# The first sequence's key half moved into the gated experts, the last experts' first products into the last feed-forward

## Chip, cores and metric

The kernel runs on one core of a Trainium2 chip. The metric is the device time of one execution in microseconds (us). Engine names in the rows: PE is TensorE, DVE is VectorE, ACT is ScalarE, POOL is GpSimd, SP is the engine that issues most DMAs.

## The reference

Input is x of shape (8, 512, 128): eight sequences of 512 tokens. Four layers follow one another, each computed on x and added to it after a normalization of its output:

1. attention over blocks of 128 tokens, 16 heads of 8;
2. gated experts: a shared expert and 8 experts of width 64, `silu(x Wg) * (x Wu) Wd`, weighed by the two largest router probabilities;
3. a recurrence layer: normalize, mix with the token before, `k`, `v`, `r` by 128x128 matrices, then over time

```
p = max(pp, u + k);  y = (exp(pp-p) * aa + exp(u+k-p) * v) / (exp(pp-p) * bb + exp(u+k-p))
p2 = max(pp + w, k); aa, bb, pp = exp(pp+w-p2)*aa + exp(k-p2)*v, exp(pp+w-p2)*bb + exp(k-p2), p2
```

 then `sigmoid(r) * y` by Wo, and a feed-forward of width 512 with squared relu and its own gate;
4. 15 experts of width 128 with relu, and a shared one, weighed by the three largest router probabilities, as `relu(x W1 + b1) W2 + b2`.

Tokens of one sequence depend on one another only within it. All eight sequences go through each layer.

## The kernel before

All five engines have an instruction stream written out by hand; semaphores join them. x stays on chip. Each layer is a function that returns one stream per engine, and the streams of the four layers are put one after the other, so an engine goes on to the next layer as soon as its own stream allows. Within a layer a body per sequence `b` is software-pipelined: pieces of the neighbouring sequences stand inside it. The order in each stream is the order of the calls in the source. A wait for a semaphore blocks everything behind it on that engine.

**Gated experts** (`swiglu_experts_layer`). A body has five steps: the shared expert, then four pairs of experts. In step i TensorE makes the gate and up products (6 matmuls of 512 columns, L908 to L910) and then the down product of two steps earlier (L1167); ScalarE makes tanh (L1099); VectorE makes two multiplications (`hide`, L1206 and L1216); GpSimd multiplies by the coefficients (`weigh`, L1057). VectorE also routes the next sequence and takes the output's moments (`out_moments`, step 3), GpSimd raises the variance to the power -1/2 (`take_power`, L118 and L121), ScalarE applies it (`out_apply`), GpSimd adds to x.

**RwkvFront** normalizes x twice for the recurrence: `take_moments` (VectorE, L67 to L109), `take_power` (GpSimd), `apply_x` (ScalarE), `second_variance` (VectorE, L1722 to L1726), `second_power` (GpSimd, L1737), `scale_xs` (ScalarE, L1748), `move_x` (TensorE, four transposes, L1760), `move_xT` (ScalarE, L1753). Before the change sequence 0 goes through it in the experts' last body (b = 7).

**Recurrence** (`rwkv_layer`). The key half of a sequence is what `k` alone gives: `project_k` (TensorE), `scan_top` (VectorE, the running maximum, L2110), `subtract_top` (L2115), two `clip` (L2120), two `distance` and four `exponent` (ScalarE), the scan of the denominator (L2125), `past(b, 0)` (GpSimd). The rest needs v and r: `enter_v`, the scan of the numerator, `now_v` (L2128 to L2133), `past(b, 1)`, `output` (reciprocal L2137, L2140, L2144), `project_x1` (L2034), `add_x1` (L2152). Before the change all of it, for sequence 0, stands at the head of the layer. The feed-forward `ffn(b)` has four chunks f of 128: a product (L2060), relu and square on ScalarE, a second product two chunks later (L2065).

**Last experts** (`relu_experts_layer`). Sixteen steps for a sequence: first product (3 matmuls, four banks in turn), `weigh` on VectorE (L1589, L1594), relu and rounding on ScalarE, the rest of the rounding `take_low` on VectorE (even steps) and GpSimd (odd steps, L1374), second product four steps later (3 matmuls, L1511). VectorE's weigh needs the coefficients, spread over the partitions by DMA in groups of five experts into slots (`spread`); they go ScalarE `move_coef` (L942), DRAM (`keep`), slot. The third group of sequence 0 may be loaded only when the recurrence layer's last sum with x is done (`before.last_add`, L1919), since its slot lies where that layer's tiles are. `second_low` (L961) is the rounding rest of the whole second weight, 128x2048 on GpSimd.

## Time and profile before

| | us |
|---|---|
| median of 3 runs | 852.6 (851.83 to 853.53) |
| the profiled execution, its own time | 849.89 |
| its span, first to last instruction | 848.2 |
| busy: PE, DVE, ACT, POOL | 699.9, 674.8, 471.7, 460.6 |
| mean granted TensorE clock | 0.929 of 2.4 GHz |

The gated experts end at about 416 us of the span, the recurrence layer runs from there to about 622, and the last experts fill the rest. A timeline row gives the start, the duration, engine and line, the tile written and the tiles read, and in brackets how long the engine stood idle before it and who released it. A row of windows gives busy time of each engine in a stretch. PEclk is the granted TensorE clock as a share of 2.4 GHz.

### The profile page before, as it was taken

Reading aid. Unit: us, or ns where it says so; the run is one execution under the profiler, and the core shown is the slowest. Engines: PE = TensorE matmul, PEld = TensorE weight load, DVE = VectorE, ACT = ScalarE, POOL = GpSimd, SP = SyncE. Lnnn points to the kernel's source line nnn. Section 1 sums busy time; section 2 is a strip of 40 time slices with the busy share of each in tenths; the row PEclk is TensorE's granted clock in tenths of the full one; section 3 lists DMA queues with packets and bytes.
Section 4 is the critical chain, followed back from the end, with each engine's and each line's share of the span. In section 5 each row is a group of like instructions: output and inputs, shape, how many; then the busy total and the mean of one; then the engine's idle time right before and its main releaser. Section 6 shows DMA issues by size and latency. Waiting matters only on the chain.

```text
span 848.2 us, 16110 instructions
## 1 busy us (share of the span) xinstructions
PE 699.9 (83%) x5728; PEld 522.5 (62%) x5728; DVE 674.8 (80%) x1807; ACT 471.7 (56%) x938; POOL 460.6 (54%) x485
## 2 busy tenths in 40 slices
PE   3878899879777788888848897887469999999996
PEld 1456677656656667777525565554457778777774
DVE  5547787866784797888788989998858998989876
ACT  4434655545455345444626667765366667776674
POOL 7524565545475366565654454553445565665554
PEclk9679999999997889999979989998789999999998
DMA  5423532382100112111100000000034345435350
GB/s 149 94 41 74 112 63 55 83 166 62 31 5 5 48 51 82 71 52 63 39 1 0 1 1 1 1 0 1 0 127 161 126 163 200 133 134 194 141 200 25
DMA packets 42288, 62.73 MB, mean 74 GB/s; under 512 B 8088, under 2 KB 33832, under 8 KB 39136
## 3 DMA queue, kind: packets, MB, share of 16 engines
q1 hardware_dynamic: 31088, 57.69, 23.0%
q10 hardware_dynamic: 11120, 4.03, 2.4%
q8 instruction: 45, 0.74, 0.4%
q14 instruction: 35, 0.29, 0.1%
...
## 4 chain that ended last, share of the span: by engine, by line
PE 34%; DVE 25%; POOL 13%; issue 11%; DMA 7%; ACT 7%; SPq 2%; ACTq 0%; POOLq 0%; DVEq 0%
DMA at_q_rows<-at_max_partsT 6%; PE bank L1511 6%; POOL re_weighed_low L1374 4%; PE bank L908 3%; PE bank L910 2%; PE bank L909 2%; PE bank L540 2%; DVE sw_gated L1206 2%; PE bank L2048 2%; PE bank L556 2%; PE bank L509 2%; PE bank L514 2%; SPq L256 2%; PE bank L489 2%; DVE sw_hidden L1216 2%
## 5 line engine op out<-in xcount | busy, mean ns | idle before, releaser
L297 POOL TENSOR_SCALAR_AFFINE_SELECT at_probs<-at_probs 128x512 f32<-128x512 f32 x128 | 81.1, 636 | 112.3 <-ACT at_probs L405 111.4
L649 DVE TENSOR_REDUCE at_neg_max<-bank 128x4 f32<-128x512 f32 x128 | 85.8, 685 | 59.7 <-PE bank L514 58.4
L1374 POOL TENSOR_TENSOR re_weighed_low<-re_weighed,re_weighed_high 128x512 fp32r<-128x512 f32 x63 | 85.0, 1349 | 84.0 <-ACT re_weighed_high L1440 73.9
L405 ACT ACTIVATE at_probs<-bank 128x512 f32<-128x512 f32 x128 | 75.9, 595 | 89.9 <-PE bank L540 87.9
L1594 DVE SCALAR_TENSOR_TENSOR re_weighed<-bank,b,re_coefs 128x512 f32<-128x512 f32 x120 | 87.7, 743 | 15.8 <-PE bank L910 13.4
L1440 ACT ACTIVATE re_weighed_high<-re_weighed 128x512 fp32r<-128x512 f32 x128 | 77.6, 627 | 18.9 <-DVE re_weighed L1594 9.0
L1435 ACT ACTIVATE re_weighed<-re_weighed 128x512 f32<-128x512 f32 x64 | 40.3, 629 | 46.7 <-DVE re_weighed L1594 46.7
L1057 POOL TENSOR_TENSOR sw_weighed<-sw_hidden,sw_coefs 128x512 f32<-128x512 f32 x32 | 41.2, 1287 | 45.0 <-DVE sw_hidden L1216 44.8
L540 PE MATMUL bank<-at_q_rows,at_k_rows 128*128 128x128 bf16 x512 | 51.0, 226 | 15.2 <-DMA at_q_rows<-at_max_partsT 13.2
L1370 DVE SCALAR_TENSOR_TENSOR re_weighed_low<-re_weighed,re_weighed_high 128x512 fp32r<-128x512 f32 x64 | 61.2, 956 | 0.0
L509 PE MATMUL bank<-at_mask,ident_bf 128*128 128x512 bf16 x128 | 51.9, 406 | 10.4 <-DVE at_neg_max L649 10.4
L908 PE MATMUL bank<-rer_x_high,high_w 128*128 128x512 f32 x128 | 57.1, 446 | 0.0
L1511 PE MATMUL bank<-re_weighed_high,re_high_w 128*128 128x512 f32 x127 | 50.8, 400 | 5.5 <-DVE re_weighed_low L1370 5.4
L514 PEld LDWEIGHTS bank<-at_k_rows,at_q_rows 96*128 96x128 bf16 x512 | 42.1, 102 | 17.9 <-issue 4.3
L514 PE MATMUL bank<-at_k_rows,at_q_rows 96*128 96x128 bf16 x512 | 52.7, 228 | 0.0
L540 PEld LDWEIGHTS bank<-at_q_rows,at_k_rows 128*128 128x128 bf16 x512 | 33.5, 100 | 29.2 <-DMA at_q_rows<-at_max_partsT 14.9
L910 PE MATMUL bank<-rer_x_low,high_w 128*128 128x512 f32 x128 | 50.9, 397 | 0.0
L909 PE MATMUL bank<-rer_x_high,low_w 128*128 128x512 f32 x128 | 50.7, 396 | 0.0
L1511 PE MATMUL bank<-re_weighed_high,re_low_w 128*128 128x512 f32 x127 | 50.3, 396 | 0.0
L1511 PE MATMUL bank<-re_weighed_low,re_high_w 128*128 128x512 f32 x127 | 50.1, 394 | 0.0
L1099 ACT ACTIVATE sw_tanh_gate<-bank 128x512 f32<-128x512 f32 x40 | 24.0, 603 | 43.2 <-PE bank L910 42.8
L556 PE MATMUL bank<-at_probs,at_v_wide 128*32 128x128 f32 x1024 | 43.4, 290 | 4.4 <-POOL at_probs L297 4.4
...
## 6 DMA issues: line engine op xcount, KB each, us to landing
re_coefs<-rer_coefs_kept SPq DMA_DIRECT2D x24, 1280.0 KB, 6.9
...
```

Source lines behind the costliest of these rows:

```text
L297: pool.affine_select(out=slot, in_=slot, compare_op=ALU.is_ge, fill=0.0, base=0, pattern=[[0, GROUP], [1, P]], channel_multiplier=-1)\
L405: act.activation(probs[:, n % PROBS, :], key_bank[u % 2][:, :], ACT.Exp, scale=SCALE)\
L509: pe.matmul(bank[:, :], ident_bf[:, :], mask[:, :].rearrange("p (a k) -> p a k", a=1).to_broadcast([P, GROUP, P]), start=True, stop=False, ...
L514: mm = pe.matmul(tile_of(bank, j), q_rows[p][0:MAX_ROW, h, t * P:(t + 1) * P], k_rows[p][0:MAX_ROW, h, t * P:(t + 1) * P], start=False, st ...
L540: mm = pe.matmul(tile_of(key_bank[u % 2], j), k_rows[p][:, h, t * P:(t + 1) * P], q_rows[p][:, h, t * P:(t + 1) * P], start=True, stop=True)
L649: dve.tensor_reduce(neg_max[:, t, g * GROUP:(g + 1) * GROUP], score_bank[u % 2][:, :].rearrange("p (j k) -> p j k", k=P), AX.X, ALU.max, n ...
L908: pe.matmul(out, high, self.x_high[p][:, :], start=True, stop=False)
L910: return pe.matmul(out, high, self.x_low[p][:, :], start=False, stop=True)
L1374: low = engine.tensor_tensor(weighed_low[:, s, :], weighed[:, i % HIDDEN, :], weighed_high[:, s, :].bitcast(FP32), ALU.subtract)
L1440: act.activation(weighed_high[:, i % PARTS, :], weighed[:, i % HIDDEN, :], ACT.Relu).then_inc(high_done, 1)
L1511: mm = pe.matmul(sum_bank[p][:, :], weight["w2"][:, i, :], h[:, s, :], start=False, stop=(i == STEPS - 1 and j == 2), skip_group_check=True)
L1594: dve.scalar_tensor_tensor(out=u, in0=z, scalar=w["b1"][:, i:i + 1], in1=coef_slots[slot][:, (i - 1) % GROUP, :], op0=ALU.add, op1=ALU.mult)\
```

## The change

Nothing is computed differently; the instructions stay but for where they stand. At the start of the recurrence layer:

- sequence 0 goes through RwkvFront one body earlier (b = 6 instead of 7, its moments in b = 5), by way of bank 7 instead of bank 0, and sequence 1 through most of it in b = 7;
- the key half of sequence 0 is spread over the experts' last body: `first_k` after step 0, `first_top` after step 1, `first_diff` after step 2, `first_distances` at step 3, `first_exponents` and `first_denom` at step 4, `first_past` behind GpSimd's last weigh and ahead of its sum of sequence 6 with x;
- at the head of the layer v is projected, then the experts' last down products, then r; `output(0)` comes ahead of `take_moments(2)`.

At its end:

- `move_parts(0)`, the transposes of the router's coefficients, goes from ahead of the last feed-forward to behind its second product, and the first two of the last experts' first products stand inside that feed-forward; `weigh` of step 0 stands ahead of the gated sum `add_ffn`;
- `second_low` goes ahead of the sum of sequence 6 with x on GpSimd;
- the normalization of the recurrence layer's last output goes into the last experts' first sequence: moments after step 3 (VectorE), power at step 3 (GpSimd), apply at step 5 (ScalarE, from step 3).

```diff
         def body(b, p):
-            last = b == SEQS - 1
-            if last:
+            last, before_last = b == SEQS - 1, b == SEQS - 2
+            if before_last:
                 next_front.norm.take_power(pool, 0)
                 next_front.second_power(pool, 0, first=True)
             weigh(b, 1)
...
             if last:
                 next_front.norm.take_power(pool, 1)
+                next_front.second_power(pool, 1)
...
             weigh(b, 4)
+            if last:
+                next_stage().first_past(pool)
...
-                if last and i == 2:
+                if before_last and i == 2:
                     next_front.apply_x(act, 0)
                     next_front.scale_xs(act, 0, first=True)
+                if before_last and i == 3:
+                    act.wait_ge(next_front.weights_loaded, next_front.weights_count)
+                    next_front.move_xT(act, 0, banks[7])
+                if last and i == 0:
+                    next_stage().first_decay(act)
+                if last and i == 2:
+                    next_front.apply_x(act, 1)
                 if last and i == 3:
-                    act.wait_ge(next_front.weights_loaded, next_front.weights_count)
-                    next_front.move_xT(act, 0)
+                    next_stage().first_distances(act)
+                if last and i == 4:
+                    next_stage().first_exponents(act)
...
-                if last and i == 3:
-                    next_front.move_x(pe, 0)
+                if before_last and i == 3:
+                    next_front.move_x(pe, 0, banks[7])
+                if last and i == 0:
+                    next_stage().first_k(pe)
...
-                if last and i == 0:
+                if before_last and i == 0:
                     next_front.second_variance(dve, 0)
+                if before_last and i == 3:
+                    next_stage().first_fill(dve)
+                if before_last and i == 4:
+                    next_front.take_moments(dve, 1)
+                if b == SEQS - 3 and i == 4:
+                    next_front.take_moments(dve, 0)
                 if last and i == 1:
-                    next_front.take_moments(dve, 1)
-                if b == SEQS - 2 and i == 4:
-                    next_front.take_moments(dve, 0)
+                    next_stage().first_top(dve)
+                if last and i == 2:
+                    next_front.second_variance(dve, 1)
+                    next_stage().first_diff(dve)
+                if last and i == 4:
+                    next_stage().first_denom(dve)
...
+                if first and i == 3:
+                    before.last_power(pool)
...
-                if first and i == 3:
+                if first and i == 5:
                     before.last_apply(act)
...
+    EARLY = 2
+    def first_products(pe, i):
+        if i == 0:
+            pe.wait_ge(weights_loaded, weights_count)
+            pe.wait_ge(front.filled, 3)
+            pe.wait_ge(low_bits_done, 1)
+        first_product_of(pe, 0, 0, i, True)
...
-                weigh(b, i, first)
+                if not first or i >= 1:
+                    weigh(dve, b, i, first)
+                if first and i == 3:
+                    before.last_moments(dve)
...
-    def move_xT(self, act, b):
+    def move_xT(self, act, b, bank=None):
+        bank = self.bank if bank is None else bank
         act.wait_ge(self.xT_moved, b + 1)
-        act.activation(self.xnT[:, 1:1 + TOK], self.bank[:, :], ACT.Identity, scale=self.w["g1"][:, :],
+        act.activation(self.xnT[:, 1:1 + TOK], bank[:, :], ACT.Identity, scale=self.w["g1"][:, :],
...
-        first.second_power(pool, 1)
-        past(0, 0)
-        past(0, 1)
+        past(pool, 0, 1)
         before.last_power(pool)
         before.last_add(pool)
...
+        next_stage().second_low(pool)
         add(SEQS - 2)
-        next_stage().second_low(pool)
+    def last_power(pool):
         norm_3.take_power(pool, SEQS - 1)
...
+    def first_decay(act):
+        act.wait_ge(weights_loaded, weights_count)
+        act.activation(exp_decay[:, :], w["decay"][:, :], ACT.Exp).then_inc(decay_done, 1)
+    def first_distances(act):
+        act.wait_ge(decay_done, 3)
+        distance(act, 0, 0)
+        distance(act, 0, 1)
+        exponent(act, 0, 0)
+        exponent(act, 0, 1)
+    def first_exponents(act):
+        exponent(act, 0, 2)
+        exponent(act, 0, 3)
...
-        act.wait_ge(weights_loaded, weights_count)
-        act.activation(exp_decay[:, :], w["decay"][:, :], ACT.Exp).then_inc(decay_done, 1)
-        first.apply_x(act, 1)
         first.scale_xs(act, 1)
-        act.wait_ge(decay_done, 3)
-        distance(0, 0)
-        distance(0, 1)
-        for n in range(4):
-            exponent(0, n)
...
+    def first_k(pe):
+        pe.wait_ge(shares_done, SHARES)
+        pe.wait_ge(weights_loaded, weights_count)
+        pe.wait_ge(filled, 4)
+        project_k(pe, 0)
...
+                        if b == SEQS - 1:
+                            if f == 2:
+                                r.move_parts(pe, 0)
+                            next_stage().first_products(pe, f - 2)
...
-            if after == 0:
-                r.move_parts(pe, 0)
...
-        pe.wait_ge(shares_done, SHARES)
-        pe.wait_ge(weights_loaded, weights_count)
-        pe.wait_ge(filled, 5)
-        project_k(0)
         pe.wait_ge(before.hidden_done, before.hiddens)
-        project_vr(0)
+        project(pe, 0, "wv", v_bank)
         before.last_down(pe)
+        project(pe, 0, "wr", r_bank)
         first.move_x(pe, 1)
         pe.wait_ge(diff_done, 1)
-        project_k(1)
+        project_k(pe, 1)
+        pe.wait_ge(filled, 5)
         project_x1(0)
...
+    def first_fill(dve):
+        for col, value in ((xnT, 0.0), (top, START), (numer, 0.0), (denom, 0.0)):
+            dve.memset(col[:, 0:1], value).then_inc(filled, 1)
+    def first_top(dve):
+        dve.wait_ge(filled, 4)
+        dve.wait_ge(decay_done, 1)
+        dve.tensor_scalar(decay[:, :], exp_decay[:, :], -1.0, None, ALU.mult).then_inc(decay_done, 1)
+        dve.wait_ge(weights_loaded, weights_count)
+        dve.tensor_scalar(minus_first[:, :], w["first"][:, :], -1.0, None, ALU.mult).then_inc(decay_done, 1)
+        dve.wait_ge(decay_done, 2)
+        scan_top(dve, 0)
+    def first_diff(dve):
+        subtract_top(dve, 0)
+        clip(dve, 0, 0)
+        clip(dve, 0, 1)
+    def first_denom(dve):
+        scan_denom(dve, 0)
...
             if after == 0:
                 r.choose(dve, 0)
+                next_stage().first_weigh(dve)
...
-        for col, value in ((xnT, 0.0), (xn2T, 0.0), (top, START), (numer, 0.0), (denom, 0.0)):
-            dve.memset(col[:, 0:1], value).then_inc(filled, 1)
-        dve.wait_ge(filled, 5)
-        dve.wait_ge(decay_done, 1)
-        dve.tensor_scalar(decay[:, :], exp_decay[:, :], -1.0, None, ALU.mult).then_inc(decay_done, 1)
-        dve.wait_ge(weights_loaded, weights_count)
-        dve.tensor_scalar(minus_first[:, :], w["first"][:, :], -1.0, None, ALU.mult).then_inc(decay_done, 1)
-        dve.wait_ge(first.rstd_2_done, 1)
-        first.second_variance(dve, 1)
-        dve.wait_ge(decay_done, 2)
-        scan_top(0)
-        subtract_top(0)
-        for n in range(2):
-            clip(0, n)
+        dve.memset(xn2T[:, 0:1], 0.0).then_inc(filled, 1)
         recurrence(0)
         before.last_moments(dve)
+        output(0)
         first.take_moments(dve, 2)
-        output(0)
         moments_1(0)
         for b in range(SEQS):
             body(b)
-        moments_3(SEQS - 1)
+    def last_moments(dve):
+        dve.wait_ge(out3_done, 2 * SEQS)
+        norm_3.take_moments(dve, SEQS - 1, lambda t: out3[(SEQS - 1) % 2][:, t, :])
```

`weigh`, `first_product_of`, `distance`, `exponent`, `past`, `project`, `scan_top`, `subtract_top`, `clip` and `scan_denom` are the former inner functions, now called with their engine; in `relu_experts_layer` the first two `first_product_of` and the first `weigh` are left out of the body of sequence 0, and `first_weigh` is that `weigh`.

VectorE in the experts' last body (b = 7), before, from the end of the moments of sequence 1 on (`rf_norm`) over `hide` of steps 2 and 3:

```order
L74 TENSOR_SCALAR rf_norm_var_eps<-rf_norm_moments 128x4 [waits rf_norm_taken]
L109 TENSOR_SCALAR rf_norm_minus_mean<-rf_norm_moments 128x4
L1206 SCALAR_TENSOR_TENSOR sw_gated<-sw_tanh_gate,bank 128x512 [waits sw_tanh_done]
L1216 SCALAR_TENSOR_TENSOR sw_hidden<-sw_gated,bank 128x512 [waits sw_weighed_done,sw_gated_done]
L1206 SCALAR_TENSOR_TENSOR sw_gated<-sw_tanh_gate,bank 128x512 [waits sw_tanh_done]
L1216 SCALAR_TENSOR_TENSOR sw_hidden<-sw_gated,bank 128x512 [waits sw_weighed_done,sw_gated_done]
```

The same place now, from `first_top` on:

```order
L2194 TENSOR_SCALAR rk_minus_first<-rwkv_first 128x1 [waits weights_1a]
L2167 SCALAR_TENSOR_TENSOR rk_top<-rk_decay,bank 128x512 [waits rk_kvr_done,rk_decay_done]
L1224 SCALAR_TENSOR_TENSOR sw_gated<-sw_tanh_gate,bank 128x512 [waits sw_tanh_done]
L1234 SCALAR_TENSOR_TENSOR sw_hidden<-sw_gated,bank 128x512 [waits sw_weighed_done,sw_gated_done]
L1764 TENSOR_TENSOR rf_var_100<-rf_norm_rstd 128x4 [waits rf_norm_rstd_done]
L1766 TENSOR_TENSOR rf_var_100<-rf_var_100,rf_norm_moments 128x4 [waits rf_var_2_done]
L1768 TENSOR_SCALAR rf_var_100<-rf_var_100 128x4 [waits rf_var_2_done]
L2172 TENSOR_TENSOR rk_diff<-bank,rk_top 128x512 [waits rk_top_done]
L2177 TENSOR_SCALAR rk_args<-rk_diff,rk_exp_decay 128x512 [waits rk_diff_done] x2
L1224 SCALAR_TENSOR_TENSOR sw_gated<-sw_tanh_gate,bank 128x512 [waits sw_tanh_done]
L1234 SCALAR_TENSOR_TENSOR sw_hidden<-sw_gated,bank 128x512 [waits sw_weighed_done,sw_gated_done]
```

The scan of the maximum, the second variance (`rf_var_100`), the difference and the two clips stand between the `hide` pairs of steps 1, 2 and 3. The moments of sequence 1 are gone to the body before.

TensorE in the recurrence layer's last feed-forward, before. bank 4 and 3 take its first products, bank 5 the second, `rer_coef_126` are the router's coefficients, bank 7 takes the first of the last experts' first products:

```order
L935 MATMUL bank0<-ident,rer_coef_126 15x128 [waits rer_top_done]
L935 MATMUL bank0<-ident,rer_coef_126 15x128 x3
L2060 MATMUL bank4<-rk_xk2_215,rwkv_wk_ffn 128x512 [waits rk_mixed2]
L2060 MATMUL bank3<-rk_xk2_215,rwkv_wk_ffn 128x512
L2060 MATMUL bank4<-rk_xk2_215,rwkv_wk_ffn 128x512 [waits rk_relu_done]
L2065 MATMUL bank5<-rwkv_wv_ffn,rk_square_217 128x128 [waits rk_square_done]
L2065 MATMUL bank5<-rwkv_wv_ffn,rk_square_217 128x128 x3
L2060 MATMUL bank3<-rk_xk2_215,rwkv_wk_ffn 128x512 [waits rk_relu_done]
...
L2065 MATMUL bank5<-rwkv_wv_ffn,rk_square_217 128x128 x3
L908 MATMUL bank7<-rer_x_high0_112,high_w1_91 128x512 [waits low2_done,rer_x_low_done,re_filled,weights_1f]
L909 MATMUL bank7<-rer_x_high0_112,low_w1_92 128x512
L910 MATMUL bank7<-rer_x_low0_114,high_w1_91 128x512
```

Now:

```order
L2123 MATMUL bank4<-rk_xk2_215,rwkv_wk_ffn 128x512 [waits rk_mixed2]
L2123 MATMUL bank3<-rk_xk2_215,rwkv_wk_ffn 128x512
L935 MATMUL bank0<-ident,rer_coef_126 15x128 [waits rer_top_done]
L935 MATMUL bank0<-ident,rer_coef_126 15x128 x3
L908 MATMUL bank7<-rer_x_high0_112,high_w1_91 128x512 [waits low2_done,rer_x_low_done,re_filled,weights_1f]
L909 MATMUL bank7<-rer_x_high0_112,low_w1_92 128x512
L910 MATMUL bank7<-rer_x_low0_114,high_w1_91 128x512
L2123 MATMUL bank4<-rk_xk2_215,rwkv_wk_ffn 128x512 [waits rk_relu_done]
L2128 MATMUL bank5<-rwkv_wv_ffn,rk_square_217 128x128 [waits rk_square_done]
L2128 MATMUL bank5<-rwkv_wv_ffn,rk_square_217 128x128 x3
L908 MATMUL bank1<-rer_x_high0_112,high_w1_91 128x512
L909 MATMUL bank1<-rer_x_high0_112,low_w1_92 128x512
```

The coefficient transposes stand behind two feed-forward products, and a first product of the last experts (`high_w1_91`) between the second chunk and the third; the next one, into bank 1, begins with the last row shown but one.

GpSimd at the end of the recurrence layer, before (`rk_norm` is the normalization of its output, `re_low_w_225` the rest of the second weight, L1374 the last experts' odd steps):

```order
L121 TENSOR_TENSOR rk_norm_shift<-rk_norm_minus_mean,rk_norm_rstd 128x4 [waits rk_norm_3_rstd_done]
L1879 TENSOR_TENSOR x_tokens<-x_tokens,rk_yn 128x512 [waits rk_yn_done] x2
L961 TENSOR_TENSOR re_low_w_225<-w,re_high_w_224 128x2048 [waits high2_done]
L118 TENSOR_TENSOR rk_norm_rstd<-rk_norm_var_eps,minus_half 128x4 [waits rk_yn_done,rk_norm_3_var_done]
L121 TENSOR_TENSOR rk_norm_shift<-rk_norm_minus_mean,rk_norm_rstd 128x4 [waits rk_norm_3_rstd_done]
L1374 TENSOR_TENSOR re_weighed_low<-re_weighed,re_weighed_high 128x512 [waits re_high_done] x2
```

Now (L1926 is the sum with x, L1401 the odd steps):

```order
L1926 TENSOR_TENSOR x_tokens<-x_tokens,rk_yn 128x512 [waits rk_yn_done]
L961 TENSOR_TENSOR re_low_w_225<-w,re_high_w_224 128x2048 [waits high2_done]
L1926 TENSOR_TENSOR x_tokens<-x_tokens,rk_yn 128x512 [waits rk_yn_done]
L1401 TENSOR_TENSOR re_weighed_low<-re_weighed,re_weighed_high 128x512 [waits re_high_done] x2
L869 TENSOR_TENSOR rer_x_low_115<-rer_xnT,rer_x_high_113 128x512 [waits rer_xnT_done]
L118 TENSOR_TENSOR rk_norm_rstd<-rk_norm_var_eps,minus_half 128x4 [waits rk_yn_done,rk_norm_3_var_done]
L121 TENSOR_TENSOR rk_norm_shift<-rk_norm_minus_mean,rk_norm_rstd 128x4 [waits rk_norm_3_rstd_done]
```

The weight's rest has gone ahead of one sum with x, and the power of the last output behind two odd steps and the split of the next x.

## Rows read from the trace of the kernel before

**Rows 1.** Windows: busy us of each engine by stretch, then PEclk, DMA share, GB/s.
```profile
383.64:399.10 15.46, 13.94 (x87) 11.76 (x87) 12.71 (x41) 7.53 (x17) 8.86 (x8) 1.00 0.22 71
...
399.10:415.77 16.67, 12.98 (x74) 10.61 (x74) 14.29 (x60) 7.76 (x18) 13.38 (x15) 1.00 0.21 64
...
415.77:438.99 23.22, 13.44 (x45) 7.95 (x46) 16.68 (x41) 10.48 (x25) 13.47 (x13) 0.75 0.00 1
...
630.00:636.00 6.00, 5.54 (x16) 4.13 (x17) 3.74 (x14) 5.05 (x11) 1.63 (x1) 0.55 0.00 0
```

**Rows 2.** Timeline, VectorE, last expert body: start, us, line, tiles, idle before.
```profile
409.14 0.67 DVE L1206 SCALAR_TENSOR_TENSOR sw_gated<-sw_tanh_gate,bank 128x512 f32<-128x512 f32 x1
...
411.22 0.69 DVE L1206 SCALAR_TENSOR_TENSOR sw_gated<-sw_tanh_gate,bank 128x512 f32<-128x512 f32 x1 [0.69 <-ACT sw_tanh_gate L1099]
...
415.08 0.69 DVE L1216 SCALAR_TENSOR_TENSOR sw_hidden<-sw_gated,bank 128x512 f32<-128x512 f32 x1
```

**Rows 3.** Timeline, GpSimd, last expert body.
```profile
410.61 1.29 POOL L1057 TENSOR_TENSOR sw_weighed<-sw_hidden,sw_coefs 128x512 f32<-128x512 f32 x1 [1.49 <-DVE sw_hidden L1216]
...
411.86 1.01 POOL L118 TENSOR_TENSOR rf_norm_rstd<-rf_norm_var_eps,minus_half 128x4 f32<-128x4 f32 x1
```

**Rows 4.** Timeline, TensorE, start of the recurrence layer.
```profile
416.14 1.26 PE L2017 MATMUL bank<-rf_xnT,share_wk 128*128 128x512 f32 x2 [2.77 <-DVE rk_denom L2219]
...
417.20 1.91 PE L2018 MATMUL bank<-rf_xnT,share_wk 128*128 128x512 f32 x2
...
436.81 2.07 PE L2034 MATMUL bank<-rwkv_wo,rk_gated 128*128 128x128 f32 x8 [8.45 <-DVE rk_gated L2144]
```

**Rows 5.** Timeline, VectorE, start of the recurrence layer.
```profile
419.21 1.22 DVE L2110 TENSOR_TENSOR_SCAN rk_top<-rk_decay,bank 128x512 f32<-128x512 f32 x1
...
420.47 0.69 DVE L2115 TENSOR_TENSOR rk_diff<-bank,rk_top 128x512 f32<-128x512 f32 x1
...
425.03 0.66 DVE L2128 TENSOR_TENSOR rk_enter_v<-rk_exps,bank 128x512 f32<-128x512 f32 x1
...
428.11 0.88 DVE L67 BATCH_NORM_STATS2 sw_norm_out_stats<-bank 128x6 f32<-128x128 f32 x4
...
429.90 0.86 DVE L67 BATCH_NORM_STATS2 rf_norm_stats<-x_tokens 128x6 f32<-128x128 f32 x4
...
431.38 3.34 DVE L2137 RECIPROCAL rk_sum_inv<-rk_sum 128x512 f32<-128x512 f32 x1
...
436.07 0.69 DVE L2144 SCALAR_TENSOR_TENSOR rk_gated<-rk_tanh_r,rk_wkv 128x512 f32<-128x512 f32 x1
```

**Rows 6.** Timeline, TensorE, last feed-forward and first expert sequence after it.
```profile
613.53 0.61 PE L935 MATMUL bank<-ident,rer_coef 128*15 128x128 f32 x4 [1.88 <-DVE rer_coef L929]
...
652.17 0.50 PE L1511 MATMUL bank<-re_weighed_high,re_high_w 128*128 128x512 f32 x1
```

**Rows 7.** Timeline, ScalarE, last feed-forward.
```profile
617.35 0.57 ACT L942 ACTIVATE rer_coefT<-bank 15x512 f32<-15x512 f32 x1
```

**Rows 8.** Page, part 6: coefficient loads, issue to landing.
```profile
re_coefs<-rer_coefs_kept SPq DMA_DIRECT2D x24, 1280.0 KB, 6.9
```

**Rows 9.** Timeline, VectorE, start of the last layer.
```profile
622.18 1.48 DVE L2172 SCALAR_TENSOR_TENSOR rk_out<-rk_kv_gated,rk_x 128x512 f32<-128x512 f32 x1
...
625.01 3.03 DVE L74 TENSOR_SCALAR rk_norm_var_eps<-rk_norm_moments 128x4 f32<-128x4 f32 x1
...
628.69 0.73 DVE L1594 SCALAR_TENSOR_TENSOR re_weighed<-bank,b,re_coefs 128x512 f32<-128x512 f32 x1
...
636.25 0.75 DVE L1594 SCALAR_TENSOR_TENSOR re_weighed<-bank,b,re_coefs 128x512 f32<-128x512 f32 x1 [1.65 <-PE bank L910]
...
650.11 1.41 DVE L1594 SCALAR_TENSOR_TENSOR re_weighed<-bank,b,re_coefs 128x512 f32<-128x512 f32 x2 [1.97 <-DMA re_coefs<-rer_coefs_kept]
```

**Rows 10.** Timeline, GpSimd, start of the last layer.
```profile
623.06 4.96 POOL L961 TENSOR_TENSOR re_low_w<-w,re_high_w 128x2048 fp32r<-128x2048 f32 x1
...
642.39 1.74 POOL L1919 TENSOR_TENSOR x_tokens<-x_tokens,rk_yn 128x512 f32<-128x512 f32 x1
```

196 lines of the change are left out of this document (104 added, 92 removed).

## The prediction

> **What bounds the kernel now.** I read the windows first, then the chain of waits, then the timeline of each engine around the two ends of the recurrence layer. The windows show where the span is not full. An expert body takes 15.46 us; the last one, which also prepares sequence 0, takes 16.67, and TensorE is busy 12.98 of it. The head of the recurrence layer, from the last `hide` to the first sum with Wo's product, takes 23.22 us with TensorE at 13.44, VectorE at 16.68, and a granted clock of 0.75 [rows 1]. There no engine is full: one sequence's chain of dependent steps runs alone. It is mostly VectorE's: scan of the maximum at 419.21, difference, the scans, normalizations, reciprocal, `gated` at 436.07 [rows 5]. TensorE waits 8.45 us for `gated` [rows 4]. From there on the sequences follow at a steady beat, so what `gated(0)` gains the layer gains.
>
> The other end is a gap too. VectorE's row at 625.01, a 128x4 operation, takes 3.03 us, to 628.04, and `weigh` of the first expert comes at 628.69 [rows 9]. GpSimd runs the weight's rest from 623.06 to 628.02 [rows 10]: the small row ends when that one does. After it TensorE is at half clock (0.55 over 630 to 636 [rows 1]), and `weigh` 4 at 636.25 waits 1.65 us for its product. At 650.11 `weigh` 11 waits 1.97 us for the third coefficient group [rows 9], which may start only after the last sum with x, GpSimd's row of 642.39, ended at 644.13 [rows 10]; so that load takes 5.98 us. TensorE's tenth second product at 652.17 [rows 6] hangs on it. From there the last experts are TensorE's, nearly without gaps, so what this product gains reaches the end.
>
> **Head of the recurrence layer.** I work in times of the span before.
>
> Body b = 6 takes over the preparation of sequence 0, which made the last body 1.21 us longer (16.67 less 15.46 [rows 1]): +1.2. Its other moved pieces on ScalarE (four applies, four scalings, `move_xT`) lie where that engine idles: it is busy 7.53 of 15.46 us [rows 1]. The moments put into b = 5 I cost at nothing, as VectorE is busy 12.71 of 15.46 us there; if that cover is gone they cost 1.5 (429.90 to 431.38 is one such group [rows 5]).
>
> In the last body the second variance of sequence 0 is gone, but `first_k` (two products of 512 columns in two passes, 1.7 at full clock) stands ahead of step 1's products. I take `hide` 2 at 0.6 later than 409.14: 409.7. `first_top` there (scan 1.22 and two tiny rows, 1.5) replaces the moments of sequence 1 (1.5), which have gone to b = 6.
>
> Then a wait is added. VectorE goes on after `hide` 2 (ends 411.1) only with the reciprocal root of sequence 1, and GpSimd makes that behind `weigh` 2, which itself needs `hide` 2: 1.29 and 1.01 [rows 3], so 413.4. VectorE stands 2.3 us; behind it queue the second variance (0.55), the difference (0.7), the clips (0.85) and `hide` 3. That makes 415.5. ScalarE's order adds a little: tanh 3 stands behind four applies that need the shift, 413.7 + 1.65 + 0.6 = 415.95. So `hide` 3 starts at 416.0 and not at 411.22 [rows 2], +4.8. From there to the last `hide` is as before (411.22 to 415.77), less about 0.2: it ends at 420.3, +4.5.
>
> TensorE meanwhile runs out of work at about 414.2 and stands 6 us. It then projects v alone. Key's projection before began at 416.14 after 2.77 us idle and needed until 418.9, its second half at 1.91 for two passes [rows 4]; I take these 2.7 us: v at 423.0. The denominator's scan and the four exponentials lie beside this. Then VectorE's rows as before: from `enter_v` to the output's moments 3.1 (425.03 to 428.11), the moments 1.8 (428.11 to 429.90), then no moments of sequence 2, and reciprocal to the end of `gated` 5.4 (431.38 to 436.76) [rows 5]. That is 423.0 + 10.3 = 433.3, or 3.5 earlier. Of the 5.4, 0.6 was GpSimd's last sum with x standing in the way of L2140; that sum now comes after it, so I take 3.8 earlier. The moments of sequence 2 (1.5) lie in the wait for Wo's product, which was 2.2 us (436.76 to 438.99). The next keys are projected by 430 and do not hold it. Bounds: -5.5 if v runs at full clock and the projection of `gated` too (it took 2.07 after 8.45 idle [rows 4], and its idle time is now 3), -1.5 if every two-input row of VectorE meets a GpSimd row.
>
> **End of the recurrence layer.** (a) TensorE waited 1.88 us for the coefficients at 613.53 and spent 0.45 transposing them [rows 6]. Now two chunks go first, from 611.65, so relu, square and `move_coef` on ScalarE come 2.4 earlier: its row of 617.35 ends at 615.5 and not 617.9 [rows 7]. Then DRAM and back: the first group was issued 1.56 us after that end and takes 6.9 [rows 8], 624.0 and not 626.4.
> (b) The feed-forward itself: 611.65, four chunks in 6.8, transposes 0.45, two moved products of 0.7 each, 0.4 of waits: 620.7 and not 621.2. The output (1.48 beside GpSimd's sum with x, as before [rows 9]) is there at 623.1.
> (c) The weight's rest (4.96) goes to 613.4 to 618.4, where VectorE waits for the feed-forward, with only `first_weigh` to do, which reads PSUM. The 3.03 row is gone, and the output's moments (1.5) are put off. What is late next is the first group's landing: `weigh` 1 at 624.0 and not 628.69, -4.7.
> (d) In VectorE's order `weigh` 1 (0.66), moments of sequence 2 (1.5), `weigh` 2 (0.66), `take_low` (0.68), the router's shift (0.7), `weigh` 3 (0.66), the late moments (1.5) follow: `weigh` 4 at 630.3, not 636.25, -5.9.
> (e) But the last sum with x is made later in that order: moments at 630.2, power behind two odd steps and the split (634.2), apply (635.8), high part 5 behind it (637.1), odd step (638.4), sum (639.9): 4.2 earlier than 644.13. Plus 5.98: the third group at 645.9, and with it `weigh` 11 and, 2.06 later, TensorE's row of 652.17 at 648.0. So 4.2 of the 5.9 is kept; the rest is idle time ahead of `weigh` 11, which grows from 1.97 to 3.6. Bounds: -5.9 if the sum is early enough, -3 if the chain of five links loses a GpSimd row (1.3) more.
>
> Sum: -3.8 - 4.2 = -8.0. The profiled execution's 849.89 us becomes 841.9. It lay 2.7 under the median of 852.6, and for that median I say 844.6 us.
>
> **A rule weighed.** VectorE's 3.03 us row ended with GpSimd's row, and its output row took 1.48 us where the same row at other sequences takes 0.69 [rows 9, 10]. The Trainium skill, page "SBUF — State Buffer", section "Who interferes with whom", says that a VectorE instruction with two SBUF inputs, or in a two-port mode, and a GpSimd instruction that reads SBUF shut each other out for the whole instruction, whichever starts first. By that rule, the trace agrees; it speaks for (c) and against the head, where scans and products of SBUF tiles now start in the same moments as `weigh` does.
>
> **Rivals.**
> 1. The head pays for itself. Place: after the last `hide`, which releases GpSimd's `weigh` 4 and VectorE's denominator scan together; then numerator scan beside `first_past`, reciprocal or L2140 beside a sum. Each collision costs up to 1.29 [rows 3], three of them 3.9, and the head's 3.8 is gone: 852.6 - 4.2 = 848.4. For it: 1.48 for 0.69. Against: v's projection hides the first. Chance 0.14.
> 2. The end is held. If the last sum with x comes as late as before less 1, the third group decides and only 1 of 4.2 is left: 847.8. Chance 0.08.
> 3. Slower. The same place, worse: the chain moments, power, apply, sum now stands behind steps 3 to 5 of three engines. It decides from a sum with x 3.8 later than 644.13 in these times, since that alone eats the head's gain. If it took until 652, the group would land at 658.0, `weigh` 11 would be 7.9 later, and the time 852.6 - 3.8 + 7.9 = 856.7. Against: each link has its row and they add to 639.9. Chance 0.06.
> 4. Nothing to be measured: both ends hand their gain to what follows, as the steady beats of the layers are set elsewhere. 852.6. Chance 0.05.
> The forecast has 0.67.
>
> **Numbers.** About 0.2%, 1.7 us, can be told from no change. Forecast's bounds: -1.5 - 3 = -4.5 (848.1) and -5.5 - 5.9 = -11.4 (841.2). The range takes in rivals 1 and 2: 841.0 to 849.0, and leaves out about 0.2. Faster: 0.67 + 0.14 + 0.08 less 0.02 for rival 1's weak end, 0.87; same 0.05 + 0.02 = 0.07; slower 0.06.
>
> **What would show it.** Right: a VectorE gap of about 2.3 us ahead of the second variance in the last expert body; the last `hide` 4 to 5 us later; `gated(0)` 3 to 5 earlier; no 3 us row on a 128x4 tile near 620; `weigh` 1 waiting for its coefficients; a wait of over 3 us ahead of `weigh` 11. Wrong: `gated(0)` less than 1.5 earlier, a last sum with x as late as before relative to `weigh` 5, or new gaps of TensorE in the middle of the last experts.

## The result, and the profile after

Changed kernel: 839.94 us, median of 4 runs (837.61 to 842.69), beside 852.22 us for the kernel before (4 runs, 849.37 to 853.53). The ratio is 0.9864, 95% interval 0.9833 to 0.9895: 1.4% faster, and clear of the noise. The forecast was 844.6 us with a range from 841.0 to 849.0; the time is 1.1 us under the range. The profiled execution of the changed kernel took 842.69 us (span 841.0 us, busy PE 698.7, DVE 667.6, ACT 471.4, POOL 460.6, granted clock 0.941), 7.2 us less than the profiled one before. So the medians are 12.3 apart and the two profiled executions 7.2, and the first question is which of the two is the change.

The last instruction that the change leaves where it was on VectorE is the last `hide` of sequence 5. I call it the mark. Timeline rows of it, before and after:

```profile
385.70 0.69 DVE L1216 SCALAR_TENSOR_TENSOR sw_hidden<-sw_gated,bank 128x512 f32<-128x512 f32 x1
```
```profile
386.59 0.69 DVE L1234 SCALAR_TENSOR_TENSOR sw_hidden<-sw_gated,bank 128x512 f32<-128x512 f32 x1
```

The traces are 0.89 us apart at that point already, by the attention layer alone: the first `hide` of the gated experts, at 288.23 and 289.12, is as far apart. Times below that compare the two traces take this off. Windows of the changed kernel for the stretches of [rows 1]: the body b = 6, the last body up to the last `hide`, the head up to the add of x1, and 6 us at the start of the last experts.

```profile
384.53:400.80 16.27, 14.98 (x91) 12.37 (x91) 14.48 (x58) 10.39 (x25) 11.01 (x11) 1.00 0.22 67
400.80:420.17 19.37, 13.52 (x75) 10.93 (x74) 15.42 (x52) 9.77 (x21) 12.29 (x13) 0.94 0.17 55
420.17:434.50 14.33, 11.30 (x41) 6.67 (x42) 11.36 (x29) 5.43 (x14) 12.07 (x10) 0.84 0.00 1
620.00:626.00 6.00, 3.72 (x15) 2.43 (x14) 5.86 (x21) 2.59 (x5) 1.27 (x1) 1.00 0.34 143
```

The head shrank from 23.22 to 14.33 us while the last body grew by 2.7 and the one before it by 0.8. GpSimd, with 12.07 of 14.33 us, is now the busiest engine there.

VectorE at the head (against [rows 2, 5]): the added wait, the last `hide`, `enter_v`, reciprocal, `gated(0)`, add of x1.

```profile
413.52 0.16 DVE L1764 TENSOR_TENSOR rf_var<-rf_norm_rstd 128x4 f32<-128x4 f32 x1 [2.37 <-POOL rf_norm_rstd L118]
...
419.48 0.69 DVE L1234 SCALAR_TENSOR_TENSOR sw_hidden<-sw_gated,bank 128x512 f32<-128x512 f32 x1
...
424.04 0.69 DVE L2211 TENSOR_TENSOR rk_enter_v<-rk_exps,bank 128x512 f32<-128x512 f32 x1 [2.73 <-PE bank L2071]
...
428.32 3.34 DVE L2220 RECIPROCAL rk_sum_inv<-rk_sum 128x512 f32<-128x512 f32 x1
...
432.42 0.69 DVE L2227 SCALAR_TENSOR_TENSOR rk_gated<-rk_tanh_r,rk_wkv 128x512 f32<-128x512 f32 x1
...
434.50 0.69 DVE L2235 SCALAR_TENSOR_TENSOR rk_x<-bank,rf_xs 128x512 f32<-128x512 f32 x1
```

TensorE there (against [rows 4]): v stands 5.90 us and then runs at half clock (granted 0.50 over its 3.79 us), Wo's product at full clock (1.00 over its 1.13 us).

```profile
420.22 2.08 PE L2070 MATMUL bank<-rf_xnT,share_wv 128*128 128x512 f32 x2 [5.90 <-DVE sw_hidden L1234]
422.09 1.92 PE L2071 MATMUL bank<-rf_xnT,share_wv 128*128 128x512 f32 x2
...
433.26 1.13 PE L2093 MATMUL bank<-rwkv_wo,rk_gated 128*128 128x128 f32 x8 [1.96 <-DVE rk_gated L2227]
```

VectorE at the end of the layer (against [rows 9]): the last add of x1, the gated sum, `weigh` 1, `weigh` 4, `weigh` 11; behind it GpSimd's weight rest and last sum with x (against [rows 10]) and ScalarE's coefficients (against [rows 7]).

```profile
595.84 0.69 DVE L2235 SCALAR_TENSOR_TENSOR rk_x<-bank,rf_xs 128x512 f32<-128x512 f32 x1
...
616.75 0.69 DVE L2252 SCALAR_TENSOR_TENSOR rk_kv_gated<-rk_tanh_g,bank 128x512 f32<-128x512 f32 x1 [5.22 <-PE bank L2128]
...
619.97 0.75 DVE L1629 SCALAR_TENSOR_TENSOR re_weighed<-bank,b,re_coefs 128x512 f32<-128x512 f32 x1 [1.17 <-DMA re_coefs<-rer_coefs_kept]
...
626.62 0.75 DVE L1629 SCALAR_TENSOR_TENSOR re_weighed<-bank,b,re_coefs 128x512 f32<-128x512 f32 x1
...
643.02 1.41 DVE L1629 SCALAR_TENSOR_TENSOR re_weighed<-bank,b,re_coefs 128x512 f32<-128x512 f32 x2 [4.32 <-PE bank L910]
```
```profile
608.36 4.55 POOL L961 TENSOR_TENSOR re_low_w<-w,re_high_w 128x2048 fp32r<-128x2048 f32 x1
...
635.11 1.75 POOL L1966 TENSOR_TENSOR x_tokens<-x_tokens,rk_yn 128x512 f32<-128x512 f32 x1
```
```profile
610.82 0.57 ACT L942 ACTIVATE rer_coefT<-bank 15x512 f32<-15x512 f32 x1
```

The 3.03 us row is gone: all 128x4 rows of VectorE at this place take 0.17. The wait ahead of `weigh` 11 has grown to 4.32 us. The trace puts it down to a product of TensorE that had long been done; the group of coefficients is what is late, as before, since the sum with x ends at 636.86, 6.2 us ahead of it.

### The profile page after: what moved, and what is told of

The parts are those of the page before. It is cut to its first block, busy times and chain, and to the rows that moved or that the text cites. A ratio compares the mean times of both kernels' runs of the same rounds, so it can differ in the third digit from the quotient of the medians.

```text
span 841.0 us, 16110 instructions
## 1 busy us (share of the span) xinstructions
PE 698.7 (83%) x5728; PEld 521.4 (62%) x5728; DVE 667.6 (79%) x1807; ACT 471.4 (56%) x938; POOL 460.6 (55%) x485
## 4 chain that ended last, share of the span: by engine, by line
PE 33%; DVE 23%; POOL 13%; issue 12%; DMA 9%; ACT 6%; SPq 3%; POOLq 0%; DVEq 0%; ACTq 0%
PE bank L1549 6%; DMA at_q_rows<-at_max_partsT 5%; POOL re_weighed_low L1401 4%; PE bank L2107 3%; PE bank L908 2%; PE bank L910 2%; PE bank L909 2%; PE bank L540 2%; DVE sw_gated L1224 2%; PE bank L556 2%; SPq L256 2%; PE bank L489 2%; DMA at_k_rows<-at_k 2%; DVE sw_hidden L1234 1%; PE bank L514 1%
## 5 line engine op out<-in xcount | busy, mean ns | idle before, releaser
L1401 POOL TENSOR_TENSOR re_weighed_low<-re_weighed,re_weighed_high 128x512 fp32r<-128x512 f32 x63 | 84.9, 1348 | 86.9 <-ACT re_weighed_high L1469 77.5
```

The lines of the kernel that those rows point to most:

```text
L1401: low = engine.tensor_tensor(weighed_low[:, s, :], weighed[:, i % HIDDEN, :], weighed_high[:, s, :].bitcast(FP32), ALU.subtract)
```

## The experiments

Fourteen kernels follow, two of them the changed kernel again and one the kernel before. One table first. A is from the mark to the add of x1 of sequence 0 (the head), B from there to the last gated feed-forward sum, C from there to the last row of VectorE; all from start to start, in the one trace of each. The median stands beside the ratio to the kernel before, run on the same chip.

| kernel | median (n) | ratio, 95% | A | B | C | A+B+C |
|---|---|---|---|---|---|---|
| before, recorded | 852.6 (3) | | 53.29 | 182.47 | 223.40 | 459.16 |
| before_again | 850.92 (10) | 0.9993 (0.9976 to 1.0011) | 53.28 | 182.44 | 223.46 | 459.18 |
| after, recorded | 839.94 (4) | 0.9864 (0.9833 to 0.9895) | 47.91 | 182.25 | 220.91 | 451.07 |
| after_again | 841.89 (6) | 0.9892 (0.9863 to 0.9921) | 47.93 | 182.34 | 220.89 | 451.16 |
| after_third | 842.7 (6) | 0.9899 (0.9880 to 0.9919) | 47.96 | 180.55 | 221.00 | 449.51 |
| head_only | 845.06 (7) | 0.9932 (0.9906 to 0.9958) | 48.01 | 181.81 | 223.52 | 453.34 |
| tail_only | 848.38 (12) | 0.9960 (0.9942 to 0.9978) | 53.46 | 181.24 | 220.76 | 455.46 |
| low_first | 847.28 (12) | 0.9963 (0.9944 to 0.9982) | 53.44 | 181.85 | 219.61 | 454.90 |
| power_first | 840.82 (5) | 0.9874 (0.9851 to 0.9897) | 46.99 | 181.20 | 220.47 | 448.66 |
| early_sum | 838.48 (5) | 0.9835 (0.9808 to 0.9863) | 47.90 | 182.24 | 216.59 | 446.73 |
| both_early | 835.6 (5) | 0.9809 (0.9786 to 0.9833) | 46.80 | 181.42 | 216.66 | 444.88 |
| no_first | 842.13 (6) | 0.9889 (0.9862 to 0.9915) | 47.92 | 183.74 | 219.63 | 451.29 |
| fill_v | 842.48 (5) | 0.9894 (0.9876 to 0.9913) | 47.54 | 181.60 | 220.58 | 449.72 |
| fill_v_behind | 843.05 (6) | 0.9889 (0.9863 to 0.9915) | 47.50 | 181.93 | 220.49 | 449.92 |
| best | 835.72 (4) | 0.9817 (0.9796 to 0.9837) | 45.70 | 181.70 | 216.56 | 443.96 |
| best_behind | 837.41 (5) | 0.9822 (0.9796 to 0.9848) | 45.67 | 183.44 | 216.56 | 445.67 |

A and C repeat within 0.11 us between the traces of one kernel (two of before, three of after), while whole executions of one kernel scatter by up to 8 us. A change of 1 us can be read off these two columns where a median of 5 runs hardly shows it; B does not repeat so well.

**The same kernels again: how large is it?** Edit: none.

> The changed kernel as it is, timed again. Theory A (the two profiled executions are right, and the rest of the difference of the medians is scatter): 7 to 9 us under the kernel before. Theory B (the medians are right, the profiled executions lay at opposite ends of their scatter): 11 to 13 us under it.

> The kernel before as it is, for a second trace of it. Theory A (executions differ by how long the attention layer takes, and by little behind it): the first hide of the gated experts stands anywhere from 284.5 to 288.5 us, and from there to the end it is 559.9 us within 1. Theory B (the first profiled execution of before was a quick one behind that point too): 561.5 or more.

> The changed kernel as it is, a third time. The traces of before (two) and after (two) agree within 0.15 us from the last hide of sequence 5 on: 459.17 and 451.1 us to the last VectorE instruction, 8.05 us apart, while the medians are 9.5 to 12 us apart. Theory A (the rest is scatter of the attention layer's round trips, in front of everything that was changed): with more executions the median moves up to 842 to 843.5 us, and the trace again has 451.1 us. Theory B (the changed kernel also gains in front of that point): the median stays at 841 or under.

Together the changed kernel has 16 runs with median 841.8 us. The kernel before was timed beside every group of kernels in the table, 65 runs with median 851.6: 9.7 us apart. A+B+C is 459.2 before and 451.1, 451.2, 449.5 after: 8.6 apart on average, of which A has 5.4, C 2.5 and B 0.7. Of the two alternatives for after_again (7 to 9 us and 11 to 13 us under the kernel before), 841.89 us fits neither: it is 9.7 under. before_again bears out theory A: 559.96 us from the first `hide` of the gated experts to the end, 559.93 in the first trace. In after_third the median did move to 842.7, as theory A said; its trace has 1.6 less than expected. Part of where the scatter comes from shows in the chain of waits, at a DMA of the attention layer that every sequence waits for. The same link in after_again (attention done 3.6 us sooner) and in tail_only, 1.75 us apart; what makes up the rest was not traced:

```profile
97.39 7.43 DMA at_q_rows<-at_max_partsT
```
```profile
97.33 9.18 DMA at_q_rows<-at_max_partsT
```

And B is not quite fixed. Windows of 440 to 595 us, after_again and then after_third:

```profile
440.00:595.00 155.00, 128.69 (x576) 85.03 (x574) 139.65 (x340) 100.45 (x198) 75.47 (x69) 0.90 0.00 1
```
```profile
440.00:595.00 155.00, 124.64 (x575) 81.04 (x574) 142.26 (x349) 100.50 (x198) 75.69 (x69) 0.93 0.00 1
```

The same code gets a granted clock of 0.90 or 0.93 in the middle of the recurrence layer, and TensorE is busy 4 us less in the second. A difference in B of up to 1.8 us can therefore come without any edit.

**Head alone and end alone.** head_only takes the changed kernel and puts all edits at the end of the layer back; tail_only takes the kernel before and makes these alone. Of them, TensorE's:

```diff
-            if after == 0:
-                r.move_parts(pe, 0)
...
+                        if b == SEQS - 1:
+                            if f == 2:
+                                r.move_parts(pe, 0)
+                            next_stage().first_products(pe, f - 2)
```

> Only the head of the recurrence layer is changed (key, maximum, exponentials and denominator of sequence 0 inside the last expert body); the end of the layer is as before. Forecast's step: -3.8 us. Theory A (the head gained more than the forecast said, since TensorE comes back to full clock before Wo's product): -5 to -5.5, with the add of x1 4.5 to 5.5 us earlier. Rival (the collisions eat it): -1 or less.

> Only the end is changed (first two products and first weigh inside the last feed-forward, late moments, power, apply, weight's rest ahead of the sum); the head is as before. Forecast's step: -4.2 us. Theory A (the chain to the last sum with x keeps only part of it): -2.3 to -2.5. If head and end together give less than the changed kernel, the two parts help each other.

Head: A falls from 53.3 to 48.0, -5.3, and the median is 6.5 us lower than that of the kernel before on the same chip (851.58). End: C falls by 2.6, B by 1.2, the median by 3.2. So the head has more than the forecast's 3.8 and the end less than its 4.2. Medians and traces agree on which is larger, and the two parts don't help each other: -5.3 and -2.6 in A and C alone are the -5.4 and -2.5 of the changed kernel.

C leaves out a part of the end, though, since the last feed-forward lies in B. From the last add of x1 to the gated sum it is 20.6 us before, 20.0 in tail_only, 20.9 in the changed kernel and 22.0 in head_only. TensorE's first feed-forward products there, six passes before and in head_only, then four in tail_only and in the changed kernel, with the window of the last:

```profile
613.98 2.84 PE L2060 MATMUL bank<-rk_xk,rwkv_wk_ffn 128*128 128x512 f32 x6
```
```profile
606.89 4.01 PE L2118 MATMUL bank<-rk_xk,rwkv_wk_ffn 128*128 128x512 f32 x6
```
```profile
613.91 1.96 PE L2081 MATMUL bank<-rk_xk,rwkv_wk_ffn 128*128 128x512 f32 x4
```
```profile
606.47 3.14 PE L2123 MATMUL bank<-rk_xk,rwkv_wk_ffn 128*128 128x512 f32 x4
...
606.47:608.50 2.03, 2.03 (x4) 1.00 (x4) 1.91 (x14) 0.68 (x2) 1.95 (x4) 0.50 0.00 0
```

In head_only and in the changed kernel they begin at half clock (0.50) and take 1.2 us longer. Like against like, counted from the last add of x1, the end gives 3.2 us (tail_only against before) or 3.7 (changed kernel against head_only), and the median of tail_only says 3.2 too. Why the clock stands at half there in some kernels and not in others is not shown; it goes with neither part of the change, as power_first, which has both, takes 1.99 us for the four.

**The weight's rest alone.** The kernel before, with two lines of GpSimd exchanged:

```diff
-        add(SEQS - 2)
         next_stage().second_low(pool)
+        add(SEQS - 2)
```

> The kernel before with one change: GpSimd takes the weight's rest ahead of the sum with x of sequence 6 at the end of the recurrence layer. Theory A (the 3.03 us row of VectorE lasted only because GpSimd held it off): that row falls to under 0.3 us, weigh 1 comes 2 to 3 us earlier and waits for its coefficients; the time falls by 0 to 1.5 us since the last sum with x is ruled by other steps. Rival (the row's length is the row's own): it stays at 3 us.

VectorE's row, 3.03 us before [rows 9], and GpSimd's two:

```profile
625.09 0.17 DVE L74 TENSOR_SCALAR rk_norm_var_eps<-rk_norm_moments 128x4 f32<-128x4 f32 x1
```
```profile
613.43 4.52 POOL L961 TENSOR_TENSOR re_low_w<-w,re_high_w 128x2048 fp32r<-128x2048 f32 x1
...
638.63 1.74 POOL L1919 TENSOR_TENSOR x_tokens<-x_tokens,rk_yn 128x512 f32<-128x512 f32 x1
```

The small row takes 0.17 us once the 128x2048 operation is over before it begins: its length was GpSimd's. The expected 0 to 1.5 us was too little: C falls by 3.8 (223.4 to 219.6) and the median by 4.3. This one exchange gives more than the whole end of the change does (C of 219.6 against 220.9; 3.8 against 3.2 counted from the last add of x1). The last sum with x ends 18.8 us behind the gated feed-forward sum here (621.53 to 640.37), 20.1 in the changed kernel (616.75 to 636.86) and 22.7 before (621.46 to 644.13): In these three C follows this number.

**The last sum made early, and the first products without it.** early_sum: the changed kernel with the moments straight behind the output, power ahead of step 1, apply and sum behind step 1. no_first: that kernel with the products, `first_weigh` and the transposes back behind the feed-forward.

```diff
-                if first and i == 3:
-                    before.last_power(pool)
-                if first and i == 5:
+                if first and i == 1:
                     before.last_add(pool)
```

> The changed kernel with the last sum with x made early: its moments straight behind the last output on VectorE, its power ahead of step 1 on GpSimd, apply behind step 1 on ScalarE, sum behind step 1 on GpSimd. Theory A (at the end of the layer the last sum with x, and the third coefficient group behind it, hold back what the first products gained; the late moments cost the end its gain): the sum ends about 10 us earlier against the last gated feed-forward output, weigh 11 no longer waits 4.3 us for its coefficients, and the time falls 2.5 to 4 us below the changed kernel. Rival (the steps of the first body are bound by VectorE and TensorE anyway): under 1 us.

> The kernel with the early last sum, but the first two products and the first weigh of the last experts, and the transposes of the coefficients, stand again behind the last feed-forward, as in the kernel before. Theory A (they bring the first coefficient group 2.4 us earlier, and with the sum out of the way weigh 1 waits for it): 1.5 to 3 us slower than with them (838.5). Rival (the end's gain is all the weight's rest and the sum): within 0.5 us.

GpSimd's last sum in early_sum, and its window of 26 us beside that of the changed kernel:

```profile
626.31 1.76 POOL L1966 TENSOR_TENSOR x_tokens<-x_tokens,rk_yn 128x512 f32<-128x512 f32 x1
```
```profile
617.00:643.00 26.00, 21.41 (x96) 15.82 (x95) 23.24 (x64) 17.36 (x34) 15.96 (x14) 1.00 0.54 181
```
```profile
617.00:643.00 26.00, 18.61 (x81) 13.13 (x79) 19.15 (x57) 12.54 (x24) 13.78 (x12) 1.00 0.35 125
```

The sum ends 11.0 us behind the gated sum and not 20.1 (about 10 earlier was expected); TensorE does 21.41 us of work in the window and not 18.61, the wait ahead of `weigh` 11 is gone, and C falls by 4.3. The median is 3.4 under that of the changed kernel's 16 runs, as expected. no_first has C = 219.6, the same as low_first: with the coefficients late, an early sum is worth nothing. With the sum late, early coefficients are worth nothing either (tail_only, 220.8); there the sum is also 1.1 us later than in low_first, and a kernel with the first products and the sum of low_first was not run. Both together give 216.6. So the first products are worth 3.0 us in C and 3.7 in the median, somewhat more than the expected 1.5 to 3, but only once the sum is out of the way (counted from the last add of x1 they are worth 4.4). In the changed kernel the late sum cancelled them.

**The reciprocal root of sequence 1 early.** power_first, and both_early with the early sum:

```diff
+            if last:
+                next_front.norm.take_power(pool, 1)
             weigh(b, 1)
...
             weigh(b, 2)
             if last:
-                next_front.norm.take_power(pool, 1)
                 next_front.second_power(pool, 1)
```

> The changed kernel with one GpSimd step moved: the reciprocal root of sequence 1 stands ahead of the first weigh of the last expert body, not behind the second. Theory A (VectorE's wait of 2.3 us ahead of the second variance is on the path that sets v and gated(0)): that wait goes, the last hide and gated(0) come 2 to 2.5 us earlier, the time falls by as much. Rival (the exponentials on ScalarE or the clock set the head): under 0.7 us.

> Both of these changes in one kernel. If the two ends are independent, the sum of the two gains: 4.5 to 6.5 us below the changed kernel, so 836 to 837 us.

VectorE goes on behind `hide` 2 without a wait. One of its tiny rows now meets GpSimd's `weigh` and takes 1.27 us:

```profile
411.41 0.16 DVE L1765 TENSOR_TENSOR rf_var<-rf_norm_rstd 128x4 f32<-128x4 f32 x1
411.60 1.27 DVE L1767 TENSOR_TENSOR rf_var<-rf_var,rf_norm_moments 128x4 f32<-128x4 f32 x1
```
```profile
418.76 2.08 PE L2071 MATMUL bank<-rf_xnT,share_wv 128*128 128x512 f32 x2 [4.07 <-DVE sw_hidden L1235]
...
431.80 2.01 PE L2094 MATMUL bank<-rwkv_wo,rk_gated 128*128 128x128 f32 x8 [2.75 <-DVE rk_gated L2228]
```

The last `hide` comes 1.8 us sooner against the mark, and `gated(0)` too. But A falls by 0.9 only: TensorE stands 2.75 us before Wo's product and not 1.96, and the product takes 2.01 us at half clock and not 1.13. The median is 1.0 under that of the changed kernel. The expected 2 to 2.5 us is wrong; it counted the wait and neither the collision that took its place nor the clock. both_early is the fastest shape with work of the kernel only: 835.6 us, 6.2 under the changed kernel, within the expected 4.5 to 6.5 in difference (836 to 837 us had been expected), and 16 under the kernel before.

**TensorE kept busy.** fill_v puts six products that nobody reads into the wait before v; best has four of them there and two before Wo's product, in both_early.

```diff
+        for _ in range(6):
+            pe.matmul(banks[0][:, :], shares["wv"][0][:, :], xnT[:, 1:1 + TOK], start=True, stop=True)
         pe.wait_ge(before.hidden_done, before.hiddens)
```

> The changed kernel with six more products of TensorE (the value projection's first half into a bank that nobody reads) in its 5.9 us of waiting for the last hide; they add nothing to the output. Theory A (TensorE projects v at half clock because it has stood still): v takes 2.0 us and not 4.0, the last downs 1.9 and not 2.4, gated(0) comes about 2 us earlier, and the time falls by 1.5 to 2.5 us. Rival (past and the sums on GpSimd set gated(0), not v): under 0.5 us. If the added products overrun the wait, it gets slower.

> Early last sum, reciprocal root ahead of the first weigh, and TensorE kept busy before v (four products) and before Wo's product (two). If all three gains add: 3.5 us (sum) + 2.4 us (root) + 1.5 to 2.5 us (clock) below the changed kernel, so 833 to 834.5 us. If the clock's gain is taken by GpSimd's sums, 835.6 us as without it.

TensorE's v and VectorE's rows from `gated(0)` on in fill_v:

```profile
419.49 1.13 PE L2070 MATMUL bank<-rf_xnT,share_wv 128*128 128x512 f32 x2 [0.73 <-DVE sw_hidden L1234]
420.46 1.02 PE L2071 MATMUL bank<-rf_xnT,share_wv 128*128 128x512 f32 x2
```
```profile
430.36 0.69 DVE L2229 SCALAR_TENSOR_TENSOR rk_gated<-rk_tanh_r,rk_wkv 128x512 f32<-128x512 f32 x1
...
432.28 1.07 DVE L74 TENSOR_SCALAR rf_norm_var_eps<-rf_norm_moments 128x4 f32<-128x4 f32 x1
...
433.36 0.69 DVE L2237 SCALAR_TENSOR_TENSOR rk_x<-bank,rf_xs 128x512 f32<-128x512 f32 x1
```

v takes 2.0 us and not 3.8, so half clock did cost what the rows said. `gated(0)` comes 1.3 us sooner (2 expected) and the add of x1 0.4; the median, expected 1.5 to 2.5 lower, doesn't fall. I took the moments of sequence 2 for what holds the add, since they end right ahead of it, and their last row stretches to 1.07 us. The next two runs put them behind:

```diff
         output(0)
-        first.take_moments(dve, 2)
         moments_1(0)
+        first.take_moments(dve, 2)
```

> The kernel with TensorE kept busy before v, and behind it: VectorE's moments of sequence 2 stand behind add_x1(0) and the moments of x1, and on GpSimd their power behind that of x1. Theory A (v at full clock made gated(0) 1.3 us earlier, and the moments of sequence 2, 2.3 us there, then held add_x1(0) back): add_x1(0) comes about 1 us earlier than with the moments ahead, and the time falls by 0.5 to 1 us. Rival (the moments only move, VectorE is as full behind add_x1): the row comes earlier but the time is the same within 0.3 us.

> The same move in the kernel with early sum, early root and busy TensorE. Theory A: 834.5 to 835.2 us. Rival: 835.7 us as without it.

```profile
432.94 0.69 DVE L2237 SCALAR_TENSOR_TENSOR rk_x<-bank,rf_xs 128x512 f32<-128x512 f32 x1 [2.31 <-POOL x_tokens L1099]
```
```profile
431.64 1.27 POOL L1099 TENSOR_TENSOR x_tokens<-x_tokens,sw_yn 128x512 f32<-128x512 f32 x1 [1.68 <-ACT sw_yn L127]
```

That theory falls: VectorE now stands 2.31 us ahead of the add of x1 with nothing else to do, and is released by GpSimd's last sum with x of the gated experts (ends 432.91). The add writes tiles that lie where that layer's were and waits for that sum. In the changed kernel the sum ends at 434.24 and Wo's product at 434.39, level, so neither a faster v nor a faster product alone can bring much. A is 47.50 for 47.54 and 45.67 for 45.70: moving the moments gains nothing, the row that the rival also expected earlier stays where it was, and the medians (843.05, 837.41) are not lower. In both_early it was the product that held the add (0.60 us of waiting for it, the sum done 0.9 earlier). There keeping TensorE busy does count: Wo's product takes 1.16 us in best and not 1.82, and A falls by 1.1, from 46.80 to 45.70, until the sum holds the add again. The medians, 835.6 and 835.72, show none of it.

## Why the forecast was right or wrong

The time missed the range on the low side, though the sum (-8.0) is close to what the traces show (-8.6). The 841.8 us of the 16 runs would lie inside the range. Four things add up.

- **The base.** I set the sum against a median of 3 runs, 852.6. With 65 runs the kernel before has 851.6. The forecast would have been 843.6.
- **The result's own scatter.** 839.94 is the median of 4 runs; 16 runs give 841.8. Of the 9.7 us between the large samples, 8.6 stand behind the mark. The other 1.1 I can't place: the profiled executions show none of it ahead of the mark, and the medians of two groups of 6 runs of the changed kernel differed by 0.8. It stays open whether it is scatter.
- **Head, -3.8 forecast, -5.4 measured.** The mechanism was right, two terms of the sum weren't. The last `hide` ends at 419.3 in times of before, not 420.3: body 6 grew by 0.8 and not 1.2, the last one by 2.7 and not 3.3. The wait on the reciprocal root was there, 2.37 us for 2.3. v took 3.8 us behind the last `hide`, not 2.7: I had used the key's row at 1.26 + 1.91 [rows 4], where the first half still ran faster; v after 5.90 us of standing took 2.08 + 1.92. These two cancel, v at 423.1 against 423.0. From there `gated(0)` ended 4.5 earlier, not 3.8: the numerator's scan and the product of `wkv`, L2140, stretched rows before, were short now, and I had taken the first as it was and of the second's 0.6 only 0.3. The step that failed is the one after it. I ended the sum at `gated` and held the projection at full clock for a bound only; Wo's product took 1.13 us and not 2.07, with TensorE standing 1.96 us ahead of it and not 8.45. That is 0.9 of the missing 1.6; the other 0.7 is `gated(0)`. The scan and L2140, before and now:
```profile
425.73 1.88 DVE L2130 TENSOR_TENSOR_SCAN rk_numer<-rk_exps,rk_enter_v 128x512 f32<-128x512 f32 x1
...
434.75 1.28 DVE L2140 TENSOR_TENSOR rk_wkv<-rk_sum_v,rk_sum_inv 128x512 f32<-128x512 f32 x1
```
```profile
424.76 1.25 DVE L2213 TENSOR_TENSOR_SCAN rk_numer<-rk_exps,rk_enter_v 128x512 f32<-128x512 f32 x1
...
431.69 0.69 DVE L2223 TENSOR_TENSOR rk_wkv<-rk_sum_v,rk_sum_inv 128x512 f32<-128x512 f32 x1
```

- **End, -4.2 forecast, -3.2 measured in tail_only, -2.2 to -2.5 in the changed kernel.** All from the last add of x1 on. In tail_only the coefficients end 2.4 earlier (forecast 2.4), the gated sum 0.6 (0.5), `weigh` 1 4.8 (4.7), `weigh` 4 5.7 (5.9), the last sum with x 3.3 (4.2), the tenth second product 3.2 (4.2). So (a) to (d) came as forecast: no 3 us row, `weigh` 1 waiting for its coefficients. The step that failed is (e), the chain of five links to the last sum: against the forecast the late moments end 0.4 later (`take_low` ahead of them took 1.19 us where I had 0.68), power 0.6, apply 0.7, the sum 0.9. The changed kernel loses another 1.0 in (a) and (b), by the half clock at the first feed-forward products, a term that the sum had at nothing: coefficients 1.5 earlier, the gated sum 0.3 later, `weigh` 1 3.7 earlier, `weigh` 4 4.6, the last sum 2.3, the tenth second product 2.1. It is the coefficients that pass the loss on, since `weigh` 1 waits 1.17 us for them. So 2.3 of the 4.6 at `weigh` 4 is kept, and a wait of 4.32 stands ahead of `weigh` 11.

So the head gave 1.6 more than forecast and the end 1.0 less by itself and 1.7 (in C) to 2.0 less in the changed kernel. That the sum came out near the traces is two errors that cancel, which is luck. Rival 1 (collisions eat the head) is refuted by head_only, though its collision was real: `weigh` 4 beside the denominator's scan took 2.12 us for 1.29, and lay beside v's projection. Rival 2 named the right place, the last sum with x, and priced it too high: 2.3 of the 4.2 was left there (3.3 in tail_only), not 1. Rival 3 did not occur: the sum came 2.3 earlier, not 3.8 later. Rival 4 is out by both kernels of one part.

low_first moved nothing but GpSimd's operation, and VectorE's row fell from 3.03 to 0.17 us; the 1.27 us row in power_first and the 1.07 us one in fill_v stood beside GpSimd operations too. The Trainium skill, page "SBUF — State Buffer", section "Who interferes with whom", says that VectorE with two SBUF inputs or in a two-port mode and GpSimd reading SBUF shut each other out for the whole instruction. By that rule, the runs agree, though no trace shows in which mode the 128x4 rows with one input ran. The forecast had the lost row in (c), but no price for the exchange by itself, which alone gives 3.8 us.
